# A new layout of V in HBM and another order of the operand loads in a macaron block

### Which function is being tuned?

```python
# x: (4, 2048, 512), 16 heads of 32
x = x + 0.5 * ffn(layernorm(x))
x = x + attention(layernorm(x))
x = x + 0.5 * ffn(layernorm(x))

def attention(x):
    q, k, v = split(heads(x @ Wqkv.T + bqkv))
    q = q * rope + rotate(q) * (1.0 - rope)
    k = k * rope + rotate(k) * (1.0 - rope)
    att = softmax(where(causal, q @ k.T / sqrt(32), -inf))
    return (att @ v) @ Wproj.T + bproj

def ffn(x):
    s = x @ Win + bin_                                # 512 -> 64
    h = relu(s[..., None] * W1 + b1)                  # 64 x 16
    g = einsum('btmh,mh->btm', h, W2) + b2
    return g @ Wout + bout                            # 64 -> 512
```

### Which lines change?

V is kept in HBM as (head group, partition, token tile, 128 columns) in place of (token, 512 columns), and in SBUF the projected values lie in a region of their own, by head group; the V load of one unit's half then reads 4 KB in one piece per partition, where it read eight pieces of 512 bytes. The last load of the first head group is cut in two: its queries go out after the last turned heads of the first stage are stored, under a semaphore of their own, its keys where they stood. Chunks of that unit are sorted in three parts by the operands they need. On SyncE's queue the q and k of the second head group now go out right behind those keys, ahead of the V loads, the pairs and the projection weights, which come last; the casts of the weights move behind unit (1, 0). Constants of the scheduler follow: more chunks beside the first stage (`BESIDE_PACE` 0.95 to 1.1).

```diff
+        projected = sb("projected", [P, GT * 3 * D])
+        qkv = projected[:, 0:GT * 2 * D].rearrange("p (j d) -> p j d", j=GT)
+        values = projected[:, GT * 2 * D:GT * 3 * D].rearrange("p (h j c) -> p h j c", h=NHG, j=GT)
...
-                sp.dma_start(v_all[tokens(g), :].rearrange("(j p) d -> p j d", p=P),
-                             qkv[:, :, 2 * D:3 * D]).then_inc(v_out, 16)
+                sp.dma_start(v_all[:, :, g * GT:(g + 1) * GT, :].rearrange("h p j c -> p h j c"),
+                             values[:, :, :, :]).then_inc(v_out, 16)
...
+                if (g, kind, *x) == LOAD_SECOND_AT:
+                    load_second_queries(sp)
...
+                some, bank = bias[:, D * n:D * n + D], ps_q[:, use % 2, :]
+                if n == 2:
+                    dve.tensor_tensor(values[:, :, j, :], bank.rearrange("p (h c) -> p h c", h=NHG),
+                                      some.rearrange("p (h c) -> p h c", h=NHG), ALU.add).then_inc(q_free, 1)
...
+        def queries_stored(eng):
+
+            last = max(h for h, (_, half) in enumerate(TURNED) if half == 0)
+            assert all(h % PARTS_SLOTS != last % PARTS_SLOTS for h in range(last + 1, HALVES))
+            eng.wait_ge(qk_out[last % PARTS_SLOTS], QK_OUT_CREDIT + KG * parts_uses * 32)
...
-BESIDE_COST = 1.03
+BESIDE_COST = 0.88
...
+def part_of(hg, g, r, c):
+
+    return 3 if (hg, g) != (0, QG - 1) else 0 if r < GT // 2 else 1 if c < 3 else 2
...
+        unit = [("chunk", hg, g, h, r, c) for h in range(HG) for r in range(GT) for c in range(chunks_of(g, r))]
+        out += sorted(unit, key=lambda x: part_of(hg, g, *x[4:6]))
...
-        src = v_all[bass.ds(g * n_tok, n_tok), hg * P:hg * P + P]
-        sp.dma_start(v_sb[a][:, g * KEY_TILES:(g + 1) * KEY_TILES, :],
-                     src.rearrange("(j p) c -> p j c", p=P)).then_inc(v_in[a][g], 16)
+        a, tiles = hg % 2, slice(g * KEY_TILES, (g + 1) * KEY_TILES)
+        sp.dma_start(v_sb[a][:, tiles, :], v_all[hg, :, tiles, :]).then_inc(v_in[a][g], 16)
...
+    def load_second_queries(sp):
+
+        before["queries_stored"](sp)
+        load_qk(sp, 0, QG - 1, 2, 1, q_second_in, "q")
...
-        load_qk(sp, 0, 1, 2, 1)
+        load_qk(sp, 0, 1, 2, 1, which="k")
+        load_qk(sp, 1, 0)
         before["stored"](sp)
         load_v(sp, 0, 1)
-        load_last_weights(sp)
+        load_qk(sp, 1, 1)
         before["pairs_stored"](sp)
         load_pairs(sp, 1)
-        for g in range(QG):
-            load_qk(sp, 1, g)
-            load_v(sp, 1, g)
+        load_v(sp, 1, 0)
+        load_v(sp, 1, 1)
+        load_last_weights(sp)
...
-        if early_rows(hg, g, r):
-            if h == 0 and r == 0 and c == 0:
+        if h == 0 and (r, c) == ((0, 0), (GT // 2, 0), (GT // 2, 3), (0, 0))[part_of(hg, g, r, c)]:
+            if part_of(hg, g, r, c) == 0:
                 pe.wait_ge(qk_early_in, 6 * 16)
-        elif h == 0 and c == 0 and (r == 0 or early_rows(hg, g, r - 1)):
-            operand_wait(pe, hg, g)
+            elif part_of(hg, g, r, c) == 1:
+                pe.wait_ge(q_second_in, 3 * 16)
+            else:
+                operand_wait(pe, hg, g)
...
-LOAD_AT, BESIDE_AT, BESIDE_PACE = (KG - 2, "qkv", 0, 1), (KG - 2, "qkv", 3, 1), 0.95
+LOAD_AT, BESIDE_AT, BESIDE_PACE = (KG - 2, "qkv", 0, 1), (KG - 2, "qkv", 3, 1), 1.1
-LOAD_EARLY_AT = (KG - 1, "qkv", 0, 1)
+LOAD_EARLY_AT, LOAD_SECOND_AT = (KG - 1, "qkv", 0, 1), (KG - 1, "turn_qk", HALVES - 1)
-    LANDED = {(0, 1, 0): 27.0, (0, 1, 1): 66.0}
+    LANDED = {(0, 1, 0): 27.0, (0, 1, 1): 59.0, (0, 1, 2): 69.0, (1, 0, 3): 81.0, (1, 1, 3): 96.0}
...
-    at = main.index(("take", 0, 0)) + 1
+    at = main.index(("take", 1, 0)) + 1
     main[at:at] = [("w_proj", kc) for kc in range(KC)]
...
-    v_all = nc.dram_tensor("v_all", (S, D), F32).ap()
+    v_all = nc.dram_tensor("v_all", (NHG, P, S // P, P), F32).ap()
```

More of the change, by code:

```diff
@@ L204, in norms_and_projections @@
         masks32 = sb("masks32", [P, 2, PARTNERS * P])
-        qkv = sb("qkv", [P, GT, 3 * D])
-        stage = qkv
+        projected = sb("projected", [P, GT * 3 * D])
+        qkv = projected[:, 0:GT * 2 * D].rearrange("p (j d) -> p j d", j=GT)
+        values = projected[:, GT * 2 * D:GT * 3 * D].rearrange("p (h j c) -> p h j c", h=NHG, j=GT)
+        stage = projected[:, :].rearrange("p (k d) -> p k d", k=KC)
         turned_in = sb("turned_in", [P, TURNED_SLOTS, 2 * D])
@@ L259, in slot_of, with sync_part @@
             return g // 2, g % 2
-        def sync_part(sp, load_first_operands, load_early_operands):
+        def sync_part(sp, load_first_operands, load_early_operands, load_second_queries):
             def tokens(g):
@@ L636, in project @@
                 dve.wait_ge(bias_in, 16)
-                dve.tensor_tensor(qkv[:, j, D * n:D * n + D], ps_q[:, use % 2, :], bias[:, D * n:D * n + D],
-                                  ALU.add).then_inc(q_free, 1)
+                some, bank = bias[:, D * n:D * n + D], ps_q[:, use % 2, :]
[3 more added lines that the diff above has]
+                else:
+                    dve.tensor_tensor(qkv[:, j, D * n:D * n + D], bank, some, ALU.add).then_inc(q_free, 1)
             def rotate(g, j):
@@ L715, in norms_and_projections @@
                 "vector": vector_part, "projected": projected, "normalised": normalised, "rotated": rotated,
-                "values_stored": values_stored, "heads_stored": heads_stored, "masks_ready": masks_ready,
+                "values_stored": values_stored, "queries_stored": queries_stored, "heads_stored": heads_stored, "masks_ready": masks_ready,
                 "banks_free": banks_free, "stored": stored, "pairs_stored": pairs_stored}
@@ L793, in chunk_width @@
     return PARTNERS * P * ((GT * g + r) % PARTNERS + 1) if c == chunks_of(g, r) - 1 else GTOK
-def early_rows(hg, g, r):
-    return (hg, g) == (0, QG - 1) and r < GT // 2
+def part_of(hg, g, r, c):
+    return 3 if (hg, g) != (0, QG - 1) else 0 if r < GT // 2 else 1 if c < 3 else 2
 def chunk_steps():
@@ L805, in chunk_steps @@
     for hg, g in UNITS:
-        for some in ([range(0, GT // 2), range(GT // 2, GT)] if early_rows(hg, g, 0) else [range(GT)]):
-            out += [("chunk", hg, g, h, r, c) for h in range(HG) for r in some for c in range(chunks_of(g, r))]
+        unit = [("chunk", hg, g, h, r, c) for h in range(HG) for r in range(GT) for c in range(chunks_of(g, r))]
+        out += sorted(unit, key=lambda x: part_of(hg, g, *x[4:6]))
     return out
@@ L885, in attention @@
     qk_in = [[sem("qk_in%d_%d" % (a, g)) for g in range(QG)] for a in range(2)]
-    qk_early_in = sem("qk_early_in")
+    qk_early_in, q_second_in = sem("qk_early_in"), sem("q_second_in")
     v_in = [[sem("v_in%d_%d" % (a, g)) for g in range(QG)] for a in range(2)]
@@ L900, in operand_wait @@
     def operand_wait(eng, hg, g):
-        eng.wait_ge(qk_in[hg % 2][g], (hg // 2 + 1) * 6 * 16)
+        apart = 3 if (hg % 2, g) == (0, QG - 1) else 0
+        eng.wait_ge(qk_in[hg % 2][g], (hg // 2 + 1) * 6 * 16 - apart * 16)
     def wait_probs(eng, hg, g, t):
@@ L944, in y_stored, with load_qk @@
         eng.wait_ge(y_out[n % 2], 16 * (n // 2 + 1))
-    def load_qk(sp, hg, g, pieces=1, piece=0, landed=None):
+    def load_qk(sp, hg, g, pieces=1, piece=0, landed=None, which="kq"):
         a = hg % 2
-        for tile, source, parts, n_tok in ((k_sb[a], k_t, (0, 1, 0), S // QG), (q_sb[a], q_t, (0, 0, 1), GTOK)):
+        for name, tile, source, parts, n_tok in (("k", k_sb[a], k_t, (0, 1, 0), S // QG),
+                                                 ("q", q_sb[a], q_t, (0, 0, 1), GTOK)):
+            if name not in which:
+                continue
             width = n_tok // pieces
@@ L962, in load_v @@
     def load_v(sp, hg, g):
-        a, n_tok = hg % 2, S // QG
-        src = v_all[bass.ds(g * n_tok, n_tok), hg * P:hg * P + P]
-        sp.dma_start(v_sb[a][:, g * KEY_TILES:(g + 1) * KEY_TILES, :],
-                     src.rearrange("(j p) c -> p j c", p=P)).then_inc(v_in[a][g], 16)
+        a, tiles = hg % 2, slice(g * KEY_TILES, (g + 1) * KEY_TILES)
+        sp.dma_start(v_sb[a][:, tiles, :], v_all[hg, :, tiles, :]).then_inc(v_in[a][g], 16)
     def load_first_operands(sp):
@@ L1242, in attention @@
     return {"sync": sync_part, "load_first_operands": load_first_operands,
-            "load_early_operands": load_early_operands, "load_first_pairs": load_first_pairs, "gpsimd_start": gpsimd_start,
+            "load_early_operands": load_early_operands, "load_second_queries": load_second_queries, "load_first_pairs": load_first_pairs, "gpsimd_start": gpsimd_start,
             "add": add, "cut": cut, "divide": divide, "tensor_step": tensor_step,
@@ L1349, in ready @@
         if kind == "chunk":
-            ready = max(self.banks[self.free_bank(x)], self.tops[-TOPS], self.LANDED.get((*x[1:3], x[4] * 2 // GT), 0.0))
+            ready = max(self.banks[self.free_bank(x)], self.tops[-TOPS], self.LANDED.get((*x[1:3], part_of(*x[1:3], *x[4:6])), 0.0))
```

(2 more changed lines are left out.)

### What does the profiler show before the change?

How to read it: one execution, slowest core, us unless ns; L and a number is a source line. 1 busy time by engine, 2 the same in 40 slices (tenths; PEclk the granted TensorE clock), 3 DMA queues, 4 the chain that set the end, 5 groups by cost and what they waited for, 6 DMA issues and landing times.

```text
span 646.3 us, 9030 instructions; the slowest of 8 cores (638.2 to 646.3 us)
## 1 busy us (share of the span) xinstructions
PE 577.4 (89%) x3280; PEld 358.0 (55%) x3280; DVE 423.1 (65%) x1022; ACT 280.0 (43%) x608; POOL 256.2 (40%) x143
## 2 busy tenths in 40 slices
PE   1788989898889998878999999999999999996986
PEld 1534766666778785435446554456445543585552
DVE  4866788657457685577567696786757848367441
ACT  2515133321211114326655576465655677512642
POOL 0270440053161585405662665633666585200000
PEclk9968989999989996787999999999899998997777
DMA  8902044323486648996000870029400060000011
GB/s 216 288 35 66 14 134 130 130 66 125 141 191 169 163 122 184 192 185 142 18 1 1 216 177 0 1 49 237 107 1 2 18 228 1 2 0 2 0 66 65
DMA packets 56860, 62.75 MB, mean 97 GB/s; under 512 B 4304, under 2 KB 40144, under 8 KB 56752
## 3 DMA queue, kind: packets, MB, share of 16 engines
q1 hardware_dynamic: 56736, 61.79, 37.0%
q10 hardware_dynamic: 80, 0.39, 0.4%
HBM read 39.63 MB, written 22.64 MB: 96 GB/s over the span
## 4 chain that ended last, share of the span: by engine, by line
PE 65%; DVE 10%; ACT 8%; DMA 7%; SPq 3%; POOL 3%; issue 3%; POOLq 0%; ACTq 0%; DVEq 0%
PE ps L1105 11%; PE ps L456 11%; PE ps L1079 11%; PE ps L1122 11%; PE ps L1142 5%; DMA s_q<-q_t 3%; DMA f_x_sb<-in_x 3%; POOL f_products L370 3%; PE ps L1729 3%; PE ps L1087 2%; ACT s_probs L1180 2%; ACT s_hid L1809 2%; PE ps L444 2%; DVE f_xn L600 2%; PE ps L1742 2%
## 5 line engine op out<-in xcount | busy, mean ns | idle before, releaser
L1180 ACT ACTIVATE s_probs<-ps 128x512 f32<-128x512 f32 (+3 forms) x384 | 160.5, 506 | 83.5 <-PE ps L1105 80.3
L1207 DVE TENSOR_REDUCE s_chunk_max<-ps 128x1 f32<-128x512 f32 x192 | 126.8, 684 | 53.2 <-PE ps L1079 53.1
L1047 POOL TENSOR_TENSOR s_sums<-s_probs 128x2048 f32<-128x2048 f32 (+1 forms) x26 | 111.3, 4279 | 81.4 <-ACT s_probs L1180 45.8
L1079 PE MATMUL ps<-s_k,s_q 96*128 96x512 f32 (+1 forms) x320 | 121.2, 436 | 12.6 <-DMA s_q<-q_t 5.8
L456 PE MATMUL ps<-f_w_mm,f_xt 128*128 128x512 f32 x480 | 119.9, 401 | 3.0 <-DVE f_qkv L637 2.3
L1105 PE MATMUL ps<-s_q,s_k 106*128 106x512 f32 (+3 forms) x384 | 119.0, 387 | 3.7 <-ACT s_probs L1180 3.2
L370 POOL TENSOR_TENSOR f_products<-f_qkv,f_rope 128x512 f32<-128x512 f32 x48 | 60.6, 1290 | 129.5 <-DVE f_qkv L637 126.2
L456 PEld LDWEIGHTS ps<-f_w_mm,f_xt 128*128 128x128 f32 x480 | 89.7, 191 | 24.3 <-DVE f_qkv L637 2.7
L1079 PEld LDWEIGHTS ps<-s_k,s_q 96*128 96x128 f32 x320 | 60.9, 198 | 60.1 <-issue 15.5
L1105 PEld LDWEIGHTS ps<-s_q,s_k 106*128 106x128 f32 x384 | 71.2, 198 | 35.8 <-ACT s_probs L1180 20.7
L1204 DVE CUSTOM_DVE_ANT_0 ps<-ps,s_masks_bf 128x256 f32<-128x256 f32 (+1 forms) x128 | 70.9, 562 | 28.2 <-PE ps L1079 27.9
(11 more groups left out here) (98 smaller groups left out, 654.2 us busy)
## 6 DMA issues: line engine op xcount, KB each, us to landing
s_k<-k_t SPq DMA_DIRECT2D x21, 512.0 KB, 12.5
k_t<-f_qk_parts SPq DMA_DIRECT2D x32, 256.0 KB, 3.4
s_q<-q_t SPq DMA_DIRECT2D x21, 256.0 KB, 13.9
q_t<-f_qk_parts SPq DMA_DIRECT2D x16, 256.0 KB, 2.9
v_all<-f_qkv SPq DMA_DIRECT2D x4, 1024.0 KB, 5.6
s_v<-v_all SPq DMA_DIRECT2D x8, 512.0 KB, 13.9
f_x_sb<-in_x SPq DMA_DIRECT2D x3, 1024.0 KB, 8.0
f_qkv<-in_w_qkv SPq DMA_DIRECT2D x4, 768.0 KB, 13.1
```

The costliest lines, as they stand in the source:

```text
L1047: eng.tensor_tensor(out, source, probs[:, tile_at[x] % PROB_SLOTS, :, c0:], ALU.add)\
L1079: mm = pe.matmul(bank[:, 0:width], q_sb[a][0:3 * DH, h, row:row + P], k_sb[a][0:3 * DH, h, GTOK * c:GTOK * c + width], start=True, stop=True)
L1180: act.activation(probs[:, tile % PROB_SLOTS, h, c0:GTOK], ps[:, bank_of["st", hg, g, t, h], c0:GTOK], ACT.Exp)\
L1207: dve.tensor_reduce(largest, scores, AX_X, ALU.max).then_inc(max_free, 1)
```

### How long did it take before?

| | |
|---|---|
| measured, median of 3 | 651.84 us (649.95 to 693.84) |
| profiled execution, its own time | 648.05 us |
| its span, slowest core (8 cores: 638.2 to 646.3) | 646.3 us |
| TensorE busy | 577.4 us, 89% |
| VectorE busy | 423.1 us, 65% |
| ScalarE busy | 280.0 us, 43% |
| GpSimd busy | 256.2 us, 40% |
| chain that ended last | PE 65%, DVE 10%, ACT 8%, DMA 7%, SPq 3% |
| idle of TensorE ended by the load of q in chunks (L1079) | 5.8 us |

### Did it help?

Change in run time: -1.2%.

| | before | after |
|---|---|---|
| median, same session (6 runs each) | 649.44 us (648.06 to 693.84) | 641.31 us (640.88 to 642.03) |
| ratio after to before | | 0.9876, 95% interval 0.9854 to 0.9897 |
| profiled execution / its span | 648.05 / 646.3 us | 641.16 / 639.4 us |
| spans of the eight cores, their mean | 638.2 to 646.3, 641.8 us | 625.2 to 639.4, 634.2 us |

The kernel is 1.2% faster, about 8 us. Ratios leave out executions that were disturbed by a lower clock on a whole die, medians do not; so the ratio is the number to compare.

A forecast was written before the change was run, and what follows sets the result against it. TensorE was taken as nearly always busy (577.4 of 646.3 us), so its idle time or low clock goes straight to the end. Idle 4.6 us and clock 4 us, together about 9 us: 652 - 9 = 643 us, range 634 to 652 us.

The forecast's parts named there:

- two gaps: TensorE running dry at 261:265 and 285:289 us, busy for 2.38 and 1.01 us; idle saved 1.6 + 3.0 us.
- the extra score work: More score work beside the projections, with last rows ordered by what has landed, fills the gap at 261:265 us.
- The queue order as the cause: Between 245 and 300 us the DMA queue is full and issue order decides; 2.5 MB leaves the second group's query load's way.
- the other gap: TensorE's gap at 261:265 us, to be filled by ordering the last rows by what has landed and more score work.
- Idle time saved: TensorE's gaps at 261:265 and 285:289 us: 1.6 + 3.0 = 4.6 us less idle time.
- Clock: Clock of 0.50 through 265:269 and 285:297 us costs up to 8 us; 4 us counted as saved.
- other gaps: Gaps from DVE and ACT that bring some low clock back, so 4 us of up to 8 us is counted.
- Landing 12 us sooner, near 277 us: Second head group's operands, with 2.5 MB out of their way at some 200 GB/s, land before TensorE needs them.
- the way to the other side: Extra score work delays projections by several microseconds, another full queue stretch follows, the gap only moves: about 655 us.
- V in 4-KB pieces "should only help": V loads go from 512-byte to 4-KB pieces, which should only help the same DMA queue; no microseconds given.

### Why was the prediction right, and where its steps missed?

The prediction was 643 us, 9 us less than before; measured were 641.31 us and a ratio of 0.9876, 8 us less. The time, the direction and the place were right, and so, roughly, were the sizes of idle time and clock. What failed is the split of the sum: it added up two gaps that each pay only when the other is open too, and it expected the extra score work to help. The change opened both at once, so the total came out in spite of that, which is in part luck.

**The main cause.** Around 250 to 290 us the first stage hands over to attention, the DMA engines are full, and TensorE must pass two gates in a row: the last queries of the first head group, then the keys and queries of the second. The change sends both loads earlier, and only together are they worth anything. On the kernel before, the earlier queries alone gave a ratio of 1.0032, the second group's operands sent first alone gave 0.999, and the two together, with V's layout and the amount of work beside the projections left as they were, gave 0.9878, which is the change's own 0.9876. Taking either out of the changed kernel gave 1.0061 and 1.008, with TensorE standing still for 12.6 and 16.1 us on the slowest core. That the two placements and the whole change give the same ratio is partly chance: later landing times in the planner (0.9878 to 0.9833) and six more score chunks beside the projections (0.984 to 0.9876) point opposite ways, neither by more than the intervals allow.

**The queue order as the cause: half right.** The prediction put 3.0 of its 4.6 us of idle time, and 12 of the 16 us of low clock, at the gap that sending the second group's operands ahead of weights, V and pairs was to close, and took the other gap as a term by itself, which sorted chunks and more score work fill. Had that been so, the queue order alone would have given more than half of the gain; it gave none that can be measured. Nor does score work fill the first gap: with the sorted chunks and all of the extra score work, but the last queries sent late again, TensorE stood still for 12.6 us there; with both placements and no extra score work the gain was whole. With only the second gate opened, the chain went through the load of the last queries instead, to between 258.7 and 262.3 us on all cores, and the clock from 245 to 265 us was 0.64 on the slowest. With only the first opened, TensorE ran out near 276 us and waited 11.1 to 13.3 us, in the order of steps that its scheduler had made; an order made for that late landing was not tried. The two gaps were not terms to be added; each hid behind the other.

**Idle time saved: somewhat too large.** The prediction counted 4.6 us less of idle TensorE. From 245 to 305 us, mean over the cores, it was busy for 54.4 us after and 50.5 us before, 3.9 us more; over the whole span its idle time fell from 68.6 to 65.7 us, 2.9 us.

**Clock: right in size.** The prediction counted 4 us, half of what the low clock could cost at most, as other gaps would bring some low clock back. Over the whole span TensorE was busy for 568.5 us in place of 573.1 us with the same 3,280 matmuls, 4.6 us less, mean over the cores of one execution each; the 2.9 us of idle time and these make up the 7.6 us by which the mean span is shorter, but for rounding. The granted clock tells less: from 245 to 305 us it rose from 0.77 to 0.95, so 60 x (0.95 - 0.77), about 11 us of full clock, came back there, more than the kernel gained. Part of it went elsewhere, as the prediction said: from 345 to 400 us the clock is 0.95 in place of 1.00. And a low clock while TensorE was idle cost no busy time: with either placement taken out of the changed kernel the clock from 245 to 305 us fell to 0.87 and 0.84, yet TensorE was busy for 568.2 and 567.9 us; next to the changed kernel they have 13.1 and 11.3 us more of idle time and no more of busy time. The order of events is plain in the kernel with the earlier queries alone: TensorE is busy for 0.00 of 4 us from 277 us on, the granted clock is 0.69 there and 0.50, the 1.2 GHz level, in the next 8 us; it is 0.61 through the 4.00 us of work from 289 us, and 1.00 from 293 us. The Trainium skill, "TensorE: Matmul & The Clock Gate", section "HAM oscillation — how this bites in real kernels", says that work behind such a wait for a load starts at the lower clock; this trace agrees, with its 0.50 and 0.61.

**Landing 12 us sooner, near 277 us: the size held, the origin did not.** On the slowest core the load ended at 282.9 us instead of 289.5 us, 6.6 us sooner, and TensorE still waited 3.8 us for queries, 0.4 us of it for the last queries of the first head group. Only on two cores had the second group's operands landed when TensorE came; six waited 1.0 to 3.5 us for them. Counted from the V store of the same core it is 30.4 us where it was 45.2 us, 14.8 us sooner. The origin had moved: V was stored at 252.5 us instead of 244.3 us, for the reason that follows.

**The extra score work: a term left out of the sum.** Six more score chunks (scores of 128 queries against up to 512 keys), 44 in place of 38, run beside the projections. The V store, near the end of the first stage, comes at 248.9 us in place of 242.5 us, mean over the cores; with 38 chunks and everything else of the change it comes at 243.9 us, so the six chunks take 5.0 of those 6.4 us. The prediction named this delay only as the way to the other side. Nothing comes back for it: the first result is stored at 294.8 us with 44 chunks and at 294.3 us with 38, and with 38 no core waits for a load of queries, where with 44 six cores do. The extra work did lift the clock from 245 to 265 us (0.97 against 0.74), and the kernel is no faster for it. The ratio with 38 was 0.984 (0.9812 to 0.9869) against 0.9876 (0.9854 to 0.9897) with 44. The intervals overlap, so whether 44 is a loss stays open; that it is a gain has no support.

**V in 4-KB pieces "should only help": no effect where it could be measured.** With 38 chunks and V alone changed, the medians were 638.25 us with 4-KB pieces and 637.93 us with 512-byte pieces; but there no core waits for a load. With 44 chunks, where cores do wait, 512-byte pieces gave 0.9873 (0.9767 to 0.998), too wide an interval to tell, and its trace has all eight cores waiting for the second group's queries, 2.3 to 6.1 us, in place of six with 1.0 to 3.5 us. The sum had given it no microseconds, and the gain does not rest on it, since both placements with V by token gave 0.9878.

**Still open.** With the queue order alone the first result was stored 5.2 us earlier than before and the span was only 0.8 us shorter; part of the rest went from 345 to 400 us, where TensorE was idle for 2.4 us in place of 1.2 us and its clock was 0.96 in place of 1.00, mean over the cores. The casts of the projection weights, 2.2 us of ScalarE, stand in that stretch (372.9 us on the slowest core) since they moved there from 300.6 us; that they are the reason is not shown, as no run moves them alone. The changed kernel has the same stretch at 0.95. The scheduler's knowledge of when operands land may be worth some 3 us (638.43 to 641.97 us without, 635.53 to 638.42 us with it). Whether 4-KB pieces of V help while TensorE waits for loads is open.

### What carries over to other kernels?

Where two loads gate the same engine one after the other, opening one can show nothing in the time: look in the chain for the next load behind the one you move, and test both together before you call either useless. Give a crowded queue's places by the time at which each load is needed, and put what is needed 90 us later (here the weights, sent at 281 us and cast at 371.6 us) last. Price the low clock by the busy time of the same instructions, not by the clock of a window: here the change took 4.6 us of busy and 2.9 us of idle time away, while in the kernels with one long stop the low clock around it added no busy time (568.2 and 567.9 us against 568.5 us). Before adding work that keeps the matmul engine busy, see what it delays: here it moved the stores, and every load behind them, by 5 us.

### What did the runs show that was not expected?

- Cutting V loads from 1,024 pieces of 512 bytes to 128 pieces of 4 KB left the queue's time almost alone, 37.5% against 36.7% of the 16 engines' span (mean of the cores), and made no difference in a kernel in which no core waits for a load. The Trainium skill, "DMA: Bandwidth & Descriptors", section "Specifications", puts the smallest size that still runs at line rate at 512 bytes; the shorter pieces here were exactly that, and this pair of runs agrees.
- Eight cores with the same program differ by up to 14 us in one execution (625.2 to 639.4 us), and most of it is there early: the V store came at 244.7 us on the fastest core and at 252.5 us on the slowest. The wait for the second group's queries followed it: none on the two cores that stored V before 245 us, 1.0 and 1.6 us on the two at 248 us, 2.4 to 3.5 us on the four at 250.4 us and later. On the six that wait, the load ends 28.0 to 30.4 us behind the core's own V store.
